# Six score tiles of forty moved from beside the second softmax to the projections, and ScalarE taking the moments of seven tiles

## The chip, the core and the metric

One core of one Trainium2 chip runs the whole program in one launch. The metric is the device time of an execution in microseconds. All times below are us unless they are marked ns.

## What is computed

Two residual blocks follow each other for 8 batches of 512 rows with 512 features. The first is gated cross attention with 16 heads of 32 features:

```python
Q = linear(layernorm(x), Wq, bq); K = linear(ctx, Wk, bk); V = linear(ctx, Wv, bv)   # split in 16 heads
scores = Q @ K.T / sqrt(32)
feats = stack([scores.mean((-2, -1)), scores.max(-1).mean(-1), softmax(scores).var(-1, ddof=1).mean(-1)])
t = exp(clip(mlp(feats), log(0.1), log(10)))          # one temperature per head
out = softmax(scores * sqrt(32) / (2 * t)) @ V
x = x + tanh(g_xattn) * linear(out, Wo, bo)
x = x + tanh(g_ffn) * ffn(layernorm(x))               # 512 -> 2048 -> 512, ternary weights, 8-bit activations
```

So each batch's scores are needed twice. A first softmax gives only features (the row maximum, and the variance of the probabilities), which give each head a temperature; a second softmax with that temperature gives the attention. For the variance of a row the kernel needs the sum and the sum of squares of its 512 exponentials.

## The kernel before, in words

The program is written by hand for five engines, each with its own stream and semaphores between them. It runs ten turns, `i` from -1 to 8 (`iterations`): turn `i` does part A of batch `i` (the first softmax), part B of batch `i - 1` (the second softmax, Wo, the feed-forward) and part P of batch `i + 1` (the projections K, V, Q). Turns 1 to 6 have all three; they are written once as a pair in a loop of three, and are called the steady turns here. Their `i` is a `Turn` object, that of the other turns a number.

**Part A** is 64 tiles of 128 rows by 512 keys, four for each head. One tile `k` takes a score product on TensorE (`score_a`, L1399, into one of four PSUM banks), a row maximum on VectorE (`row_max`, L969), an exp on ScalarE (`first_exp`, L759, into one of three slots of `etile`), and a pass of row statistics on VectorE (`row_stat`, L979). `tile_a` has VectorE do the maximum of `k` and then the statistics of `k - 2`. `late_exp(b, k)` has ScalarE do the exp of `k - 1`, and, where tile `k - 2` is one of ScalarE's own, its square:

```python
                if k >= E_LATE:
                    first_exp(b, k - E_LATE)
                if k > E_LATE and by_act(b, k - E_LATE - 1):
                    square(b, k - E_LATE - 1)
```

A tile of ScalarE's own (`by_act`) has no pass of VectorE: the exp sums its row into the accumulator, and a Square activation with an accumulator (`square`, L769) sums the squares. `stats_by_act` (L986 to L989) then brings these two sums into the form that the other tiles' statistics have. Before the change only the last twelve tiles of turn 7 are such tiles. After its 64 tiles a turn computes the features (`features`, L1026 to L1040), whose small MLP gives the temperature.

**Where the tiles stand** is a plan: `A_PLAN` for the steady turns, `A_PLAN_0` and `A_PLAN_7` for turns 0 and 7. Its first number is how many tiles go beside the second softmax, which runs in 16 sets (`set_tiles` deals them out as two or three to a set); the 16 numbers after it are how many go to each of 16 points beside the projections (`dense_tiles`): points 0 to 3 are the four products for K, 4 to 7 those of Wo, 8 to 11 those of V, 12 to 15 those of Q. All engines walk the same plan in the same order.

**A set** (`score_b` L1405, `second_exp` L791, `values` L1418, `denominators` L1429) is four transposed score products in two alternating banks, four exps, and four products each for the values and the denominators of the set before; after every fourth set VectorE copies and transposes the result (`normalise`, L1008 to L1018), and after sets 8 and 13 it does the statistics of two tiles of x (`stat_x`, L1127).

**A projection** is 12 products (13 with a bias row) into one bank (`split_product`, L1378, L1381), with the point's first tile ahead of them and the others spread among them. What stands where, in a steady turn, at V and Q:

- TensorE: V products 0 to 2 with their tiles, the tiles of point 11 alone, then a wait until the banks of the X transposes and of V products 0 to 2 are free (`drained`), then Q products 0 to 3; the fourth V product comes later, in the feed-forward.
- ScalarE (`v_out`): for each of V products 0 to 2 the tiles of its point and then the copy out of the bank (L850, which frees it); then the tiles of point 11; then for each Q product its tiles and two copies (`qk_out`, L820, L824).
- VectorE: the tiles of point 8, then the norm of the residual (`norm_residual`, L1054), the tiles of point 9, then the quantisation of the feed-forward's input (`quantise_x`, L1059 to L1065), then the tiles of points 10 to 15, then the features.

Beside Wo, VectorE adds each product to the residual (`residual`, L1099) and takes its statistics (L1047). In the feed-forward, 128 rows at a time, VectorE takes maxima and quantises (`scale_h`, `quantise_h`, L1165 to L1182), TensorE transposes and multiplies (L1592, L1581, L1616).

Of the kernel before, what the change touches and what calls it, by code (L numbers as in the profile page):

```python
# [22 lines left out]
ALU = mybir.AluOpType  # L23
ACT = mybir.ActivationFunctionType
AX = mybir.AxisListType
# [3 lines left out]
H, DK = 16, 32  # L29
HID = 2048  # L30
DH = 64
T = S // P
C = D // P
KC = HID // P
NB = HID // S
G4 = P // DK
# [10 lines left out]
SETS = C * T  # L47


A_PLAN = (40, (2, 2, 2, 2, 1, 1, 1, 1, 1, 1, 1, 1, 2, 2, 2, 2))  # L50
A_PLAN_0 = (28, (3, 3, 3, 3, 0, 0, 0, 0, 3, 3, 3, 3, 3, 3, 3, 3))
A_HEAD = 4
A_PLAN_7 = (48, (3, 3, 3, 3, 2, 2, 0, 0, 0, 0, 0, 0, 0, 0, 0, 0))
# [4 lines left out]
A_BANKS, E_SLOTS, E_LATE, S_LATE = 4, 3, 1, 2  # L58
EARLY = A_BANKS


def by_act(i, k):

    return isinstance(i, int) and (i == 7 and k >= H * T - 3 * T)


BY_ACT = sum(by_act(7, k) for k in range(H * T))
assert all(sets + sum(dense) == H * T for sets, dense in (A_PLAN_0, A_PLAN, A_PLAN_7))

LINKS_NORM, LINKS_W, LINKS_M, LINKS_F = 3 * C, 6, 11, 5 * T  # L70
# [109 lines left out]
def nth(b, per, k):  # L180


    return (b + 1) * per + k
# [30 lines left out]
def stages(i):  # L214

    if isinstance(i, int):
        return 0 <= i < B, 1 <= i <= B, i + 1 < B
    return True, True, True


def flamingo_kernel(nc, x, ctxT, g_xattn, g_ffn, WqT, bq, WkT, bk, WvT, bv, WoT, bo,
                    w1T, b1, w2T, b2, w3T, b3, f1T, f2T, out):
    with ExitStack() as ctx:
        def sb(name, shape, dt=F32):
            return ctx.enter_context(nc.sbuf_tensor(name, shape, dt))

        def sem(name):
            return ctx.enter_context(nc.semaphore(name))
# [38 lines left out]
        etile = sb("etile", [P, E_SLOTS, S])  # L267
# [39 lines left out]
        stat = sb("stat", [P, H * T, 6])  # L307
# [4 lines left out]
        feat = sb("feat", [P, 3, H])  # L312
# [50 lines left out]
        def per_batch(name, events):  # L363
            s = sem(name)
            per[name] = (s, events)
            return s
# [3 lines left out]
        a_exp = per_batch("a_exp", H * T)  # L370
        a_stat = per_batch("a_stat", H * T)
        squared, act_link = sem("squared"), sem("act_link")
# [37 lines left out]
        def slot_of(n):  # L410
            return (n % G4) * C + n // G4

        def a_plan(i):
            return {0: A_PLAN_0, 7: A_PLAN_7}[i] if isinstance(i, int) else A_PLAN

# [319 lines left out]
        def _(act):  # L735
# [16 lines left out]
            def first_exp(b, k):  # L752
                n, t = k // T, k % T
                act_waits.wait_ge(a_max, nth(b, H * T, k + 1))
                act_waits.wait_ge(a_stat, nth(b, H * T, max(0, k + 1 - E_SLOTS)))
                if k >= E_SLOTS and by_act(b, k - E_SLOTS):
                    act_waits.wait_ge(squared, squares_by(b, k - E_SLOTS))
                at = slot_of(n) * T + t
                nc.scalar.activation(etile[:, k % E_SLOTS, :], a_ps[k % A_BANKS][:, :], ACT.Exp,  # L759
                                     bias=nmax[:, slot_of(n), t:t + 1], scale=1.0,  # L760
                                     accum_out=stat[:, at, 1:2] if by_act(b, k) else None).then_inc(a_exp, 1)

            def squares_by(b, k):
                return sum(by_act(b, n) for n in range(k + 1))

            def square(b, k):
                at = slot_of(k // T) * T + k % T
                act_waits.wait_ge(a_exp, nth(b, H * T, k + 1))
                nc.scalar.activation(etile[:, k % E_SLOTS, :], etile[:, k % E_SLOTS, :], ACT.Square,  # L769
                                     accum_out=stat[:, at, 2:3]).then_inc(squared, 1)  # L770

            def late_exp(b, k):
                if k >= E_LATE:
# [3 lines that stand above are left out]
                if k == H * T - 1:  # L777
                    for late in range(H * T - E_LATE, H * T):
                        first_exp(b, late)
                    for late in range(H * T - E_LATE - 1, H * T):  # L780
                        if by_act(b, late):
                            square(b, late)
# [163 lines left out]
        def _(dve):  # L946
            dve_waits = Waits(dve, stood)
            vec = nc.vector
# [23 lines left out]
            def row_stat(b, k):  # L972
                if by_act(b, k):
                    return
                covered = 1
                while k + covered < H * T and by_act(b, k + covered):
                    covered += 1
                dve_waits.wait_ge(a_exp, nth(b, H * T, k + 1))
                vec.bn_stats(stat[:, slot_of(k // T) * T + k % T, :], etile[:, k % E_SLOTS, :]).then_inc(a_stat, covered)  # L979

            def stats_by_act(i):
                by_tile = stat[:, :, :].rearrange("p (h t) f -> p h t f", t=T)
                own = by_tile[:, 2 * C - 1::C, :, :]
                mean, mean_too, rest = (own[:, :, :, f] for f in (1, 4, 5))
                dve_waits.wait_ge(squared, BY_ACT)
                vec.tensor_scalar(mean, mean, 1.0 / S, None, ALU.mult).then_inc(act_link, 1)  # L986
                dve_waits.wait_ge(act_link, 1)
                vec.tensor_copy(mean_too, mean)
                vec.scalar_tensor_tensor(out=rest, in0=mean, scalar=-float(S), in1=mean,  # L989
                                         op0=ALU.mult, op1=ALU.mult).then_inc(act_link, 1)  # L990
                dve_waits.wait_ge(act_link, 2)

            def tile_a(b, k, looked=False):

                if not looked:
                    row_max(b, k)
                if k >= S_LATE:
                    row_stat(b, k - S_LATE)
# [22 lines left out]
            def features(b, par):  # L1021

                c = Chain(dve_waits, m_link, LINKS_M, b)
                dve_waits.wait_ge(a_stat, nth(b, H * T, H * T))
                total, diff, square, inv = (mstep[:, k, :] for k in range(4))
                c.link(vec.tensor_tensor(total, stat[:, :, 1], stat[:, :, 4], ALU.add))  # L1026
                c.link(vec.tensor_tensor(diff, stat[:, :, 1], stat[:, :, 4], ALU.subtract))
                c.link(vec.tensor_tensor(diff, diff, diff, ALU.mult))
                c.link(vec.tensor_tensor(square, stat[:, :, 2], stat[:, :, 5], ALU.add))
                c.link(vec.scalar_tensor_tensor(out=square, in0=diff, scalar=S / 4.0, in1=square,  # L1030
                                                op0=ALU.mult, op1=ALU.add))
                c.link(vec.tensor_tensor(total, total, total, ALU.mult))
                c.link(vec.reciprocal(inv, total))
                c.link(vec.tensor_tensor(square, square, inv, ALU.mult))
                c.link(vec.tensor_tensor(qkprod[:, :], qksum[par][:, 0:C], qksum[par][:, C:2 * C], ALU.mult))
                c.link(vec.tensor_tensor(feat[:, 0, :].rearrange("p (g c) -> p g c", g=G4),
                                         qkprod[:, :].unsqueeze(1).broadcast_to([P, G4, C]),
                                         qmask[:, :].unsqueeze(2).broadcast_to([P, G4, C]), ALU.mult))
                c.link(vec.tensor_reduce(feat[:, 1, :], nmax[:, :, :], AX.X, ALU.add))
                vec.tensor_reduce(feat[:, 2, :], square.rearrange("p (h t) -> p h t", t=T), AX.X, ALU.add) \  # L1040
                    .then_inc(feat_done, 1)
                c.end()

# [206 lines left out]
            def body(i, par):  # L1250
                has_a, has_b, has_p = stages(i)
# [27 lines left out]
                if has_b and has_p:  # L1279
                    c = Chain(dve_waits, w_link, LINKS_W, i - 1)  # L1280
                elif has_b:
                    c = Chain(dve_waits, end_link, LINKS_END, i - 8)
# [33 lines left out]
                for late in range(H * T - S_LATE, H * T) if has_a else ():  # L1316
                    row_stat(i, late)
                if second:
                    dve_waits.wait_ge(tern_pool, 2)
                if has_a and isinstance(i, int) and i == 7:  # L1320
                    stats_by_act(i)
                if has_a:
                    features(i, par)
# [21 lines left out]
                if has_b:  # L1345
                    result(i, T - 1)

            iterations(dve, dve_waits, body)


# [361 lines left out]
```

## Time and profile before

| what | value |
|---|---|
| three runs | median 1365.51 us (1363.05 to 1365.74) |
| the profiled execution | 1362.88 us, of which the span from first to last instruction 1360.9 us |
| TensorE matmuls | 1185.5 us busy, 87% of the span |
| VectorE | 1097.6 us, 81% |
| ScalarE | 932.9 us, 69% |
| GpSimd | 424.0 us, 31% |
| mean granted TensorE clock | 0.959 of full speed |
| row maxima (L969), x512 | 345.5 us busy on VectorE |
| row statistics (L979), x500 | 339.9 us busy on VectorE |
| first exps (L759), x512 | 369.4 us busy on ScalarE |

How to read it: the profile shows one execution. Shares are averages over stages with different limits, so a stage is read by itself. An instruction's time runs from its start to its last write, and the next one on the same engine may start before that, so what two neighbouring instructions cost is the distance of their starts. The bracket behind a row of the timeline is the engine's idle time before it, and whose work ended that.

### The profile page before, as it was taken

Reading aid. Unit: us, or ns where it says so; the run is one execution under the profiler, and the core shown is the slowest. Engines: PE = TensorE matmul, PEld = TensorE weight load, DVE = VectorE, ACT = ScalarE, POOL = GpSimd, SP = SyncE. Lnnn points to the kernel's source line nnn. Section 1 sums busy time; section 2 is a strip of 40 time slices with the busy share of each in tenths; the row PEclk is TensorE's granted clock in tenths of the full one; section 3 lists DMA queues with packets and bytes.
Section 4 is the critical chain, followed back from the end, with each engine's and each line's share of the span. In section 5 each row is a group of like instructions: output and inputs, shape, how many; then the busy total and the mean of one; then the engine's idle time right before and its main releaser. Section 6 shows DMA issues by size and latency. Waiting matters only on the chain.

```text
span 1360.9 us, 23535 instructions
## 1 busy us (share of the span) xinstructions
PE 1185.5 (87%) x6684; PEld 438.3 (32%) x6684; DVE 1097.6 (81%) x2051; ACT 932.9 (69%) x1568; POOL 424.0 (31%) x403
## 2 busy tenths in 40 slices
PE   5736669999999989999999989999999999959988
PEld 2202221244214431244214441244214441224234
DVE  7299679988798969988798969988798979985156
ACT  5464579855896659856896759856795759865833
POOL 4279474520244104520245104520245100210120
PEclk9857879999999999999999999999999999979989
DMA  8710221122212211122212211122212110000000
GB/s 296 233 49 14 63 63 34 46 47 55 71 48 48 47 50 32 48 47 55 71 48 48 47 49 33 48 47 55 71 48 48 43 36 32 1 0 33 32 0 31
DMA packets 35473, 73.70 MB, mean 54 GB/s; under 512 B 7952, under 2 KB 7952, under 8 KB 34832
## 3 DMA queue, kind: packets, MB, share of 16 engines
q1 hardware_dynamic: 35344, 72.13, 18.2%
q8 instruction: 62, 1.02, 0.3%
q14 instruction: 67, 0.55, 0.1%
HBM read 38.39 MB, written 8.39 MB: 34 GB/s over the span
## 4 chain that ended last, share of the span: by engine, by line
PE 50%; DVE 27%; issue 10%; ACT 9%; POOL 1%; SPq 1%; DMA 1%; DVEq 1%; ACTq 0%; POOLq 0%
PE b_ps L1378 10%; DVE stat L979 7%; DVE nmax L969 6%; PE o_ps L1616 6%; PE o_ps L1378 5%; PE o_ps L1418 4%; ACT region L791 4%; PE b_ps L1405 4%; PE z_ps L1378 4%; PE a_ps L1399 4%; ACT etile L759 3%; DVE hmax L1165 2%; PE z_ps L1616 2%; PE z_ps L1429 2%; PE b_ps L1581 2%
## 5 line engine op out<-in xcount | busy, mean ns | idle before, releaser
L759 ACT ACTIVATE etile<-a_ps,nmax 128x512 f32<-128x512 f32 x512 | 369.4, 733 | 141.2 <-DVE nmax L969 141.0
L791 ACT ACTIVATE region<-b_ps,inv2t 128x512 f32<-128x512 f32 x512 | 354.7, 758 | 49.1 <-PE b_ps L1405 45.0
L969 DVE TENSOR_REDUCE nmax<-a_ps 128x1 f32<-128x512 f32 x512 | 345.5, 677 | 45.1 <-PE a_ps L1399 41.4
L979 DVE BATCH_NORM_STATS2 stat<-etile 128x6 f32<-128x512 f32 x500 | 339.9, 683 | 12.5 <-ACT etile L759 12.1
L1399 PE MATMUL a_ps<-kst,qst 96*128 96x512 f16 x512 | 201.4, 398 | 58.7 <-ACT etile L759 44.4
L1405 PE MATMUL b_ps<-qst,kst 97*128 97x512 f16 x512 | 192.6, 388 | 20.9 <-DVE region L1191 7.7
L1418 PE MATMUL o_ps<-region,vbuf 128*32 128x512 f32 x1024 | 137.9, 606 | 12.4 <-ACT region L791 7.1
L1429 PE MATMUL z_ps<-region,ones 128*32 128x512 f32 x1024 | 136.2, 604 | 8.4 <-DVE region L1011 8.4
L1405 PEld LDWEIGHTS b_ps<-qst,kst 97*128 97x128 f16 x512 | 49.1, 96 | 290.0 <-ACT region L791 258.9
L669 POOL TENSOR_TENSOR region<-region 128x512 f16<-128x512 f32 x64 | 76.4, 1194 | 202.5 <-ACT region L824 202.3
L625 POOL TENSOR_TENSOR region<-region 128x512 f32<-128x512 f32 x32 | 40.9, 1278 | 287.3 <-DVE region L1018 287.3
L1165 DVE TENSOR_REDUCE hmax<-region 128x1 f32<-128x512 f32 x128 | 82.1, 680 | 12.7 <-ACT region L902 11.4
L598 POOL CAST c_hi<-cin 128x512 f16<-128x512 f32 x28 | 17.1, 611 | 241.3 <-DMA cin<-in_ctxT_dram 240.7
L1399 PEld LDWEIGHTS a_ps<-kst,qst 96*128 96x128 f16 x512 | 50.8, 100 | 108.4 <-ACT etile L759 58.4
L1616 PE MATMUL o_ps<-f,region 128*128 128x512 fp8e4 x352 | 79.6, 379 | 0.0
L1581 PE MATMUL b_ps<-f,region 128*128 128x512 fp8e4 x256 | 62.2, 380 | 14.3 <-DVE region L1191 11.7
L902 ACT ACTIVATE region<-b_ps,xmax 128x512 f32<-128x512 f32 x64 | 43.5, 689 | 25.9 <-PE b_ps L1581 25.5
L646 POOL TENSOR_SCALAR cin<-cin,mv,rstd 128x512 f32<-128x512 f32 x28 | 58.0, 2080 | 2.8 <-POOL rstd L637 2.6
L912 ACT ACTIVATE region<-b_ps 128x1024 f16<-128x1024 f16 x31 | 31.7, 1023 | 31.6 <-PE b_ps L1592 30.9
L1008 DVE TENSOR_SCALAR region<-o_ps 128x512 f32<-128x512 f32 x32 | 21.8, 680 | 37.0 <-PE o_ps L1418 37.0
L635 POOL TENSOR_SCALAR rstd<-mv 128x2 f32<-128x2 f32 (+1 forms) x25 | 5.8, 232 | 136.7 <-DVE mv L1304 52.4
L1616 PEld LDWEIGHTS o_ps<-f,region 128*128 128x128 f16 x352 | 33.8, 98 | 38.0 <-issue 1.1
(313 smaller groups left out, 2001.7 us busy)
## 6 DMA issues: line engine op xcount, KB each, us to landing
kst<-region SPq DMA_DIRECT2D x96, 128.0 KB, 2.3
qst<-region SPq DMA_DIRECT2D x96, 128.0 KB, 2.3
xres<-in_x_dram SPq DMA_DIRECT2D x8, 1024.0 KB, 5.6
out_dram<-xres SPq DMA_DIRECT2D x32, 256.0 KB, 2.1
cin<-in_ctxT_dram SPq DMA_DIRECT2D x30, 256.0 KB, 2.7
cin<-in_x_dram SPq DMA_DIRECT2D x28, 256.0 KB, 2.6
kst<-in_f1T_dram SPq DMA_DIRECT2D x2, 1024.0 KB, 12.1
qst<-in_f2T_dram SPq DMA_DIRECT2D x2, 1024.0 KB, 11.0
```

Of the source, the lines that this page charges most:

```text
L759: nc.scalar.activation(etile[:, k % E_SLOTS, :], a_ps[k % A_BANKS][:, :], ACT.Exp, bias=nmax[:, slot_of(n), t:t + 1], scale=1.0, accum_out ...
L791: nc.scalar.activation(probs[:, (s + 1) % 2, g, :], b_ps[g % 2][:, :], ACT.Exp, scale=inv2t[:, slot:slot + 1]).then_inc(b_exp, 1)
L969: vec.tensor_reduce(nmax[:, slot_of(k // T), k % T:k % T + 1], a_ps[k % A_BANKS][:, :], AX.X, ALU.max, negate=True).then_inc(a_max, 1)
L979: vec.bn_stats(stat[:, slot_of(k // T) * T + k % T, :], etile[:, k % E_SLOTS, :]).then_inc(a_stat, covered)
L1165: ins = vec.tensor_reduce(hmax[:, n:n + 1], hbuf[t % 2][:, n * S:(n + 1) * S], AX.X, ALU.max, apply_absolute_value=True)
L1378: ins = mat(mm_ps[bank_n][:, :], left[l](c), right[r](c), start=(c, l, r) == pairs[0], stop=bias is None and (c, l, r) == pairs[-1])
L1399: mat(a_ps[k % A_BANKS][:, :], qst[par][0:SHIFT, slot, t * P:(t + 1) * P], kst[par][0:SHIFT, slot, :], start=True, stop=True).then_inc(a_f ...
L1405: mat(b_ps[g % 2][:, :], kst[par][0:SHIFT + 1, slot, k * P:(k + 1) * P], qst[par][0:SHIFT + 1, slot, :], start=True, stop=True).then_inc(b ...
L1418: ins = mat(o_ps[g * DK:(g + 1) * DK, :], vbuf[par][:, k, n * DK:(n + 1) * DK], probs[:, (s + 1) % 2, g, :], start=k == 0, stop=k == T - 1)
L1429: ins = mat(z_ps[g * DK:(g + 1) * DK, :], ones32[:, 0:DK], probs[:, (s + 1) % 2, g, :], start=k == 0, stop=k == T - 1)
L1581: ins = mat(mm_ps[bank_n][:, :], xqT[:, c, t * P:(t + 1) * P], f1[:, c, n * S:(n + 1) * S], start=c == 0, stop=c == C - 1)
L1616: ins = mat(mm_ps[bank_n][:, :], hT[t % 2][:, k, :], f2[:, k, :], start=k == 0, stop=k == KC - 1)
```

## The change

The plan of the steady turns puts 34 tiles instead of 40 beside the second softmax. Of the 16 points, those of Wo get two tiles instead of one, those of V two, two, two and one instead of one each, and the last of Q one instead of two. In the steady turns tiles 43, 45, 47, 49, 51, 53 and 55 become ScalarE's own: the exp accumulates, a square follows, the pass of VectorE is left out, and `stats_by_act` runs ahead of the features. So that such tiles can be addressed with one step, `stat` is now stored by tile number `k` instead of by slot, and the last sum of the features reads it in that order. Turns 0 and 7 keep their plans.

```diff
-A_PLAN = (40, (2, 2, 2, 2, 1, 1, 1, 1, 1, 1, 1, 1, 2, 2, 2, 2))
+A_PLAN = (34, (2, 2, 2, 2, 2, 2, 2, 2, 2, 2, 2, 1, 2, 2, 2, 1))
...
+def act_tiles(i):
+
+    if isinstance(i, int):
+        return range(H * T - 3 * T, H * T) if i == 7 else range(0)
+    return range(43, 57, 2)
+
+
 def by_act(i, k):
-
-    return isinstance(i, int) and (i == 7 and k >= H * T - 3 * T)
-
-
-BY_ACT = sum(by_act(7, k) for k in range(H * T))
+    return k in act_tiles(i)
...
-                at = slot_of(n) * T + t
                 nc.scalar.activation(etile[:, k % E_SLOTS, :], a_ps[k % A_BANKS][:, :], ACT.Exp,
                                      bias=nmax[:, slot_of(n), t:t + 1], scale=1.0,
-                                     accum_out=stat[:, at, 1:2] if by_act(b, k) else None).then_inc(a_exp, 1)
+                                     accum_out=stat[:, k, 1:2] if by_act(b, k) else None).then_inc(a_exp, 1)
 
             def squares_by(b, k):
-                return sum(by_act(b, n) for n in range(k + 1))
+                steady = len(act_tiles(Turn(1, 0)))
+                return (b - 1 if b != 7 else 6) * steady + len([n for n in act_tiles(b) if n <= k])
...
-                                     accum_out=stat[:, at, 2:3]).then_inc(squared, 1)
+                                     accum_out=stat[:, k, 2:3]).then_inc(squared, 1)
...
-                vec.bn_stats(stat[:, slot_of(k // T) * T + k % T, :], etile[:, k % E_SLOTS, :]).then_inc(a_stat, covered)
+                vec.bn_stats(stat[:, k, :], etile[:, k % E_SLOTS, :]).then_inc(a_stat, covered)
 
             def stats_by_act(i):
-                by_tile = stat[:, :, :].rearrange("p (h t) f -> p h t f", t=T)
-                own = by_tile[:, 2 * C - 1::C, :, :]
-                mean, mean_too, rest = (own[:, :, :, f] for f in (1, 4, 5))
-                dve_waits.wait_ge(squared, BY_ACT)
+                own = act_tiles(i)
+                mean, mean_too, rest = (stat[:, own.start:own.stop:own.step, f] for f in (1, 4, 5))
+                steady, before = len(act_tiles(Turn(1, 0))), i - 1 if not isinstance(i, int) else 6
+                link = before * 2
+                dve_waits.wait_ge(squared, before * steady + len(own))
                 vec.tensor_scalar(mean, mean, 1.0 / S, None, ALU.mult).then_inc(act_link, 1)
-                dve_waits.wait_ge(act_link, 1)
+                dve_waits.wait_ge(act_link, link + 1)
...
-                vec.tensor_reduce(feat[:, 2, :], square.rearrange("p (h t) -> p h t", t=T), AX.X, ALU.add) \
+                vec.tensor_reduce(feat[:, 2, :].rearrange("p (g c) -> p c g", g=G4),
+                                  square.rearrange("p (c g t) -> p c g t", g=G4, t=T), AX.X, ALU.add) \
...
-                if has_a and isinstance(i, int) and i == 7:
+                if has_a and len(act_tiles(i)) > 0:
                     stats_by_act(i)
```

## Rows read from the trace of the kernel before

**Rows 1.** Busy time by stage (sets, Wo, V); columns: window, length, each engine, PEclk.

```profile
352.00:412.00 60.00, 56.15 (x347) 11.76 (x342) 55.63 (x100) 56.69 (x98) 29.25 (x29) 1.00 0.18 58
424.30:436.40 12.10, 12.06 (x57) 5.48 (x57) 8.36 (x14) 3.89 (x7) 5.52 (x6) 1.00 0.58 131
438.20:448.50 10.30, 9.53 (x48) 4.17 (x45) 9.47 (x22) 6.20 (x9) 1.28 (x2) 1.00 0.01 2
```

**Rows 2.** Timeline of TensorE in the sets; columns: start, length, instruction, idle time before.

```profile
356.01 0.39 PE L1405 MATMUL b_ps<-qst,kst 97*128 97x512 f16 x1
...
357.76 0.39 PE L1405 MATMUL b_ps<-qst,kst 97*128 97x512 f16 x1
...
361.49 0.39 PE L1405 MATMUL b_ps<-qst,kst 97*128 97x512 f16 x1
...
384.53 1.06 PE L1429 MATMUL z_ps<-region,ones 128*32 128x512 f32 x8 [1.41 <-DVE region L1011]
...
410.16 1.07 PE L1418 MATMUL o_ps<-region,vbuf 128*32 128x512 f32 x8 [0.93 <-ACT region L791]
```

**Rows 3.** Timeline of ScalarE in the sets.

```profile
386.43 0.69 ACT L759 ACTIVATE etile<-a_ps,nmax 128x512 f32<-128x512 f32 x1 [1.70 <-DVE nmax L969]
...
408.24 0.71 ACT L791 ACTIVATE region<-b_ps,inv2t 128x512 f32<-128x512 f32 x1
408.82 0.71 ACT L759 ACTIVATE etile<-a_ps,nmax 128x512 f32<-128x512 f32 x1
```

**Rows 4.** Timeline of VectorE beside V.

```profile
439.05 0.66 DVE L969 TENSOR_REDUCE nmax<-a_ps 128x1 f32<-128x512 f32 x1
...
440.73 1.91 DVE L1054 TENSOR_SCALAR region<-xres,mv,rstd 128x512 f32<-128x512 f32 x4 [0.43 <-POOL rstd L637]
442.76 0.69 DVE L969 TENSOR_REDUCE nmax<-a_ps 128x1 f32<-128x512 f32 x1
...
443.97 2.27 DVE L1059 TENSOR_REDUCE xmax<-region 128x4 f32<-128x2048 f32 x1
...
448.62 0.68 DVE L969 TENSOR_REDUCE nmax<-a_ps 128x1 f32<-128x512 f32 x1
```

**Rows 5.** Timeline of ScalarE in turn 7, a square and the exp after it.

```profile
1196.10 0.63 ACT L769 ACTIVATE etile<-etile 128x512 f32<-128x512 f32 x1
...
1196.71 0.68 ACT L759 ACTIVATE etile<-a_ps,nmax 128x512 f32<-128x512 f32 x1
```

**Rows 6.** Timeline of ScalarE beside V, the third copy and the exp behind it.

```profile
447.55 0.60 ACT L850 ACTIVATE vbuf<-o_ps 128x512 f32<-128x512 f32 x1 [1.85 <-PE o_ps L1381]
449.41 0.69 ACT L759 ACTIVATE etile<-a_ps,nmax 128x512 f32<-128x512 f32 x1 [1.27 <-DVE nmax L969]
```

**Rows 7.** Timeline of TensorE, the first tile of V and the first of Q.

```profile
438.26 0.39 PE L1399 MATMUL a_ps<-kst,qst 96*128 96x512 f16 x1
...
448.50 0.39 PE L1399 MATMUL a_ps<-kst,qst 96*128 96x512 f16 x1 [0.77 <-ACT vbuf L850]
```

**Rows 8.** Timeline of VectorE, a turn's last maximum, and `stats_by_act` in turn 7.

```profile
461.45 0.69 DVE L969 TENSOR_REDUCE nmax<-a_ps 128x1 f32<-128x512 f32 x1 [0.23 <-PE a_ps L1399]
...
1215.66 0.17 DVE L986 TENSOR_SCALAR stat<-stat 128x12 f32<-128x12 f32 x1
```

**Rows 9.** Timeline of TensorE in turns 0 and 8, two gaps.

```profile
165.93 0.38 PE L1399 MATMUL a_ps<-kst,qst 96*128 96x512 f16 x1 [2.97 <-ACT region L840]
...
1319.42 1.01 PE L1542 MATMUL b_ps<-ident,region 128*128 128x128 f16 x8 [4.47 <-DVE region L1091]
1321.23 1.01 PE L1581 MATMUL o_ps<-f,region 128*128 128x512 fp8e4 x2 [0.80 <-ACT region L856]
```

**Rows 10.** Busy time in stretches after those gaps; PEclk is the third column from the end.

```profile
165.00:170.00 5.00, 4.07 (x19) 1.88 (x20) 3.65 (x7) 3.04 (x6) 0.00 (x0) 1.00 0.00 0
1318.00:1318.50 0.50, 0.00 (x0) 0.00 (x0) 0.43 (x4) 0.00 (x0) 0.00 (x0) 0.63 0.00 0
1325.00:1325.50 0.50, 0.50 (x4) 0.26 (x3) 0.43 (x3) 0.50 (x1) 0.00 (x0) 1.00 0.00 0
```

More of the change, by code:

```diff
@@ L757, in first_exp @@
                     act_waits.wait_ge(squared, squares_by(b, k - E_SLOTS))
-                at = slot_of(n) * T + t
                 nc.scalar.activation(etile[:, k % E_SLOTS, :], a_ps[k % A_BANKS][:, :], ACT.Exp,
                                      bias=nmax[:, slot_of(n), t:t + 1], scale=1.0,
-                                     accum_out=stat[:, at, 1:2] if by_act(b, k) else None).then_inc(a_exp, 1)
+                                     accum_out=stat[:, k, 1:2] if by_act(b, k) else None).then_inc(a_exp, 1)
             def squares_by(b, k):
-                return sum(by_act(b, n) for n in range(k + 1))
+                steady = len(act_tiles(Turn(1, 0)))
+                return (b - 1 if b != 7 else 6) * steady + len([n for n in act_tiles(b) if n <= k])
             def square(b, k):
-                at = slot_of(k // T) * T + k % T
                 act_waits.wait_ge(a_exp, nth(b, H * T, k + 1))
                 nc.scalar.activation(etile[:, k % E_SLOTS, :], etile[:, k % E_SLOTS, :], ACT.Square,
-                                     accum_out=stat[:, at, 2:3]).then_inc(squared, 1)
+                                     accum_out=stat[:, k, 2:3]).then_inc(squared, 1)
             def late_exp(b, k):
@@ L990, in stats_by_act @@
                                          op0=ALU.mult, op1=ALU.mult).then_inc(act_link, 1)
-                dve_waits.wait_ge(act_link, 2)
+                dve_waits.wait_ge(act_link, link + 2)
             def tile_a(b, k, looked=False):
```

## The prediction

> **What bounds the kernel now.** I read the chain of waits first (it runs mostly over TensorE, then VectorE, through the projections, the score products and the row statistics), then the busy time by stage of one steady turn, and then the engines' timelines where two of them are nearly full. Six of the ten turns are steady and repeat to within about a microsecond, so I work out one turn and multiply by six; the other four keep their plans.
>
> Sets (second softmax). Three engines are full at once [rows 1]: of 60 us TensorE is busy 56.2, ScalarE 56.7, VectorE 55.6. TensorE alone would be faster: half a set with one tile takes 1.75 us (356.01 to 357.76), so a set with two tiles takes 3.50, and the three-tile set from 357.76 takes 3.73 [rows 2]; a tile costs 0.22 there. Forty tiles alternate two and three. From set 3 to set 15 that makes 7 x 3.73 + 6 x 3.50 = 47.1 us, but the trace needs 51.5 (357.76 to 410.16, less the 0.93 of idle time before that row). Of the 4.4 lost, 1.41 is a wait for VectorE at 384.53; most of the rest is ScalarE: exps follow each other at 0.57 us (408.24, 408.82), and set 3 to 15 issue 52 + 33 = 85 of them, 48.5 us, plus its own wait of 1.70 for a maximum [rows 3]. So here ScalarE sets the pace, and TensorE is close behind it.
>
> Projections. TensorE is the bound beside K and Wo (12.06 of 12.10 busy); ScalarE has 8 us to spare beside Wo, VectorE 3.7 [rows 1]. Beside V VectorE is nearly full, 9.5 of 10.3 us: there the residual's norm and its quantisation stand between the tiles.
>
> **The change, part by part, for one steady turn.**
>
> 1. *Six tiles fewer in the sets.* Set 3 to 15 then hold 28 tiles: 11 x 3.50 + 2 x 3.73 = 46.0 us on TensorE, 80 x 0.57 = 45.6 on ScalarE. VectorE's wait at 384.53 stays: the o copy, the two x statistics, a tile and the z transpose come in the same order, and TensorE asks 0.2 earlier, so 1.6. The wait of 0.93 at the end halves to about 0.4, as ScalarE is no longer behind. That is 48.0 for 52.4 (357.76 to 410.16). Two engines at 98% cost something: 0.03 to 0.1 us per set, say 0.4. **-4.0** (from -3.0, if each two-tile set keeps a wait of 0.1, to -4.6).
>
> 2. *Four tiles more beside Wo.* TensorE is the bound, so 4 x 0.22 = **+0.9**. VectorE gets four maxima and one statistic more, 5 x 0.6 = 3.0 us (a tile's pair takes 443.97 - 442.76 = 1.21 [rows 4]) into 3.7 of idle time; it stays in step. ScalarE gets its squares here and beside V: seven a turn at 0.61 with the accumulator's read [rows 5], 4.3 us, in idle time, except one (part 3). Without that cover each would cost its 0.61.
>
> 3. *Three tiles more beside V.* Here order matters more than load. TensorE may start Q only when the copies of V products 0 to 2 have freed their banks (`drained`). Today ScalarE meets before the third copy only the exp of tile 53; the copy starts at 447.55 and TensorE goes on at 448.50, after 0.77 of idle time. The exp that has to wait for VectorE (449.41, 1.27 idle) comes *behind* the copy [rows 6, 7]. Now point 10 holds two tiles, 54 and 55, so the call for 55 puts the exp of 54 and the square of 53 *ahead* of the copy; and the maximum of 54 stands on VectorE behind `quantise_x`. Counted from the start of V's first tile (438.26 [rows 7]), with durations from [rows 4]: maximum of 50 at 0.8; statistic 48 and maximum 51 to 2.6; norm (440.73 to 442.76) 2.0, to 4.6; a pair and a maximum (52, 50, 53), 1.8, to 6.4; quantisation (443.97 to 448.62) 4.65, to 11.1; the maximum of 54 starts there, its exp 0.8 later (448.62 to 449.41) at 11.9, the square at 12.4, the copy at 13.1, and TensorE goes on 0.95 after a copy starts (447.55 to 448.50): 14.0. TensorE has its own work done at 10.24 - 0.77 + 3 x 0.22 = 10.1, so it stands for **3.9 us** instead of 0.77, and Q begins 14.0 - 10.24 = **+3.8** later (from +3.2, if the square's part overlaps, to +4.4, if one more pair gets ahead). Behind that wait stand all of Q's products and tiles 57 to 63, and so VectorE, which idles until they come.
>
> 4. *One tile fewer beside Q*: **-0.2**.
>
> 5. *The tail.* Today the last maximum (461.45) falls inside Q's last product [rows 8]. Tile 63 then opens that product, some 7 x 0.22 = 1.5 us earlier, but its exp waits for the copies of the third Q product; the three small operations of `stats_by_act` take some 0.17 each (1215.66 in the last turn that has them today [rows 8]), 0.5 together. Their wait for `squared` is met: the last square is three tiles old. Features and the MLP move by 0 to -1.0; I take **-0.4**. The new step 7 of `squared` adds only register work under running instructions, and the store by k and the strided sum cost nothing: same instructions, same sizes. No DMA and nothing on SP or POOL is moved.
>
> 6. *The clock.* After a 4.47 us gap of TensorE (before 1319.42 [rows 9]) the granted clock fell from 1.00 to 0.5, the lower of the two levels (1.2 instead of 2.4 GHz), in the half microsecond from 1318.0, some 3.2 us into the gap; it was back at 1.00 by 1325.0 [rows 10], after 3.7 us of steady work from 1321.23. A gap of 2.97 us (before 165.93) left it at 1.00 in the whole stretch after. The new gap, 3.9, is nearer to the one that fell. 3.7 us at half rate lose 1.85; bounds 0 (no fall) and 2.8 (from the first matmul at 1319.42 to 1325, half lost). I take **+1.8**. Nothing returns it: VectorE and ScalarE wait for Q's tiles.
> The Trainium skill, "TensorE: Matmul & The Clock Gate", section "HAM oscillation — how this bites in real kernels", says that waits between batches of matmuls that are long enough put the engine back to half rate, paid anew at each of them. The rows agree; by that rule the price comes six times, by the shorter gap of the rows never.
>
> Sum: -4.0 + 0.9 + 3.8 - 0.2 - 0.4 + 1.8 = +1.9 a turn, **+11 us** in six. Against the profiled execution (1362.9, span 1360.9) that is 1374; it lies 2.6 below the median of the runs shown, 1365.5, so against that 1376. About 0.2% (2.7 us) is what a measurement of this kernel can tell from no change.
>
> **The rivals.**
>
> *A: the stand before Q is short and the offload pays (faster).* If the copy of V's third product got its turn before VectorE is through quantising, the sum is -4.0 + 0.9 + 0.7 (three tiles) - 0.2 - 0.4 = -3.0 a turn, 1365.5 - 18 = 1348. It decides at the start of Q: from 3.3 us of idle time there downward, with the clock at 1.00, the sum is a gain that can be measured. For it: ScalarE's spare time [rows 1]. Against: ScalarE runs in order, and the exp of 54 cannot precede a maximum that stands behind 4.65 us of quantisation [rows 4].
> The Trainium skill, "Perfetto Trace Analysis", section "Optimizing Scalar/DVE Operations", says that with VectorE saturated, offloading to ScalarE may make sense; that rule speaks for this outcome, and the stage beside V bears out its premise [rows 1]. Chance 0.12.
>
> *B: the stand is there, the clock does not fall (about no change).* Sum +0.1 a turn, 1366, within 1361 to 1369 by the bounds of parts 1 and 3. For it: the gap of 2.97 us that cost nothing [rows 9, 10]; 3.9 is only 0.7 longer than the 3.2 at which the other fell. Chance 0.17.
>
> *C: more is lost than forecast.* The set stage gives back only 3.0 and the low clock takes 2.8: -3.0 + 0.9 + 3.8 - 0.2 - 0.4 + 2.8 = +3.9, 1389. Chance 0.05.
>
> *D: the change moves no work* is ruled out by the plan's numbers.
>
> **How the numbers follow.** Forecast 0.66, from 1368 to 1385 by its own bounds. The range 1362 to 1387 takes in the forecast and most of B and leaves out A and the end of C, some 0.17. Faster by over 0.2%: A and a third of B, 0.17. Within 0.2%: half of B and the low end of the forecast, 0.12. Slower: 0.71.
>
> **What would show it.** Right: TensorE's wait for the V copy grows from 0.77 to near 3.9 us in each of six turns, with ScalarE waiting just before for the maximum of tile 54; granted clock below 1.00 in the first Q products of most steady turns; the stretch from set 3 to set 15 near 48.4 us, with few waits for ScalarE's second exps; Wo's four products 0.9 us longer. Wrong: a stand below 3.3 us (A), a clock of 1.00 throughout (B), or a set stage that gives more than 5 us, which would put the whole near no change even with the stand.

## The result, and the profile after

The changed kernel takes 1379.69 us, the median of four runs (1378.73 to 1383.81); the kernel before, run beside it, 1365.24 (1363.05 to 1365.74). The ratio is 1.0115, 95% interval 1.0091 to 1.0139: slower, by 14.45 us or 2.4 us in each of the six steady turns. The prediction said 1376.0, from 1362 to 1387, with 0.71 on slower.

The profiled execution is the longest of the four, 1383.81 us (span 1381.8). The waits of TensorE in it show one line that grew by more than 1 us, that for the V copy, from 4.5 us in six waits to 23.3 (the columns are the sum, the count and the longest). Before:

```profile
PE a_ps L1399 <- ACT vbuf L850: 4.5, 6, 0.8
```

After:

```profile
PE a_ps L1403 <- ACT etile L761: 44.7, 24, 10.4
PE a_ps L1403 <- ACT vbuf L852: 23.3, 6, 3.9
PE z_ps L1433 <- DVE region L1014: 9.3, 6, 1.6
PE o_ps L1422 <- ACT region L793: 6.6, 9, 0.9
```

The second line of these is the stand ahead of Q, the time that TensorE is idle there, one for each steady turn. Its one turn that the prediction works in, told by VectorE from the maximum of tile 50 to that of tile 54:

```profile
440.08 0.66 DVE L971 TENSOR_REDUCE nmax<-a_ps 128x1 f32<-128x512 f32 x1
...
441.84 1.91 DVE L1058 TENSOR_SCALAR region<-xres,mv,rstd 128x512 f32<-128x512 f32 x4
...
445.67 2.28 DVE L1063 TENSOR_REDUCE xmax<-region 128x4 f32<-128x2048 f32 x1
...
450.32 0.68 DVE L971 TENSOR_REDUCE nmax<-a_ps 128x1 f32<-128x512 f32 x1
...
456.91 0.69 DVE L971 TENSOR_REDUCE nmax<-a_ps 128x1 f32<-128x512 f32 x1 [2.29 <-PE a_ps L1403]
```

ScalarE in the same stretch: the exp of tile 54, the square of 53, the third V copy.

```profile
447.05 0.21 ACT L761 ACTIVATION_READ_ACCUMULATOR etile<-a_ps,nmax 128x1 f32 x1
451.19 0.69 ACT L761 ACTIVATE etile<-a_ps,nmax 128x512 f32<-128x512 f32 x1 [3.93 <-DVE nmax L971]
451.77 0.62 ACT L771 ACTIVATE etile<-etile 128x512 f32<-128x512 f32 x1
452.29 0.19 ACT L771 ACTIVATION_READ_ACCUMULATOR etile<-etile 128x1 f32 x1
452.38 0.59 ACT L852 ACTIVATE vbuf<-o_ps 128x512 f32<-128x512 f32 x1
```

And TensorE, the first tile of V, the first of Q, and the next of Q:

```profile
439.28 0.39 PE L1403 MATMUL a_ps<-kst,qst 96*128 96x512 f16 x1
...
453.28 0.60 PE L1403 MATMUL a_ps<-kst,qst 96*128 96x512 f16 x1 [3.88 <-ACT vbuf L852]
...
456.24 0.63 PE L1403 MATMUL a_ps<-kst,qst 96*128 96x512 f16 x1
```

Before, the copy waited only for its own product and TensorE for 0.77 us [rows 6, 7]. Now ScalarE is idle for 3.93 us, until 451.19, though the third product is ready in its bank from about 449.2: the exp of tile 54 stands ahead of the copy, and VectorE reaches that maximum only after the quantisation. When TensorE goes on, a product's row reads 0.60 to 0.63 instead of 0.38 or 0.39. The busy time by short stretches shows why (PEclk is the third column from the end):

```profile
449.30:451.30 2.00, 0.11 (x1) 0.00 (x0) 2.00 (x5) 0.11 (x1) 0.00 (x0) 1.00 0.00 0
451.30:452.30 1.00, 0.00 (x0) 0.00 (x0) 1.00 (x3) 1.00 (x3) 0.00 (x0) 0.57 0.00 0
...
457.00:458.00 1.00, 1.00 (x4) 0.34 (x3) 1.00 (x2) 0.00 (x0) 0.00 (x0) 0.50 0.00 0
458.00:459.00 1.00, 1.00 (x6) 0.42 (x5) 0.20 (x1) 0.00 (x0) 0.00 (x0) 0.87 0.00 0
459.00:460.00 1.00, 1.00 (x6) 0.46 (x5) 0.83 (x2) 0.97 (x3) 0.00 (x0) 1.00 0.00 0
```

TensorE stopped at 449.40 (453.28 less 3.88). The granted clock fell to half, 1.2 GHz, during the stand, and came back to 2.4 GHz only between 458 and 459, when TensorE had worked for about 5 us again.

Where the time lies, as means over the steady turns 2 to 6 of each profiled execution, before, after and in the experiments that follow. A stage is the distance between first products on TensorE's timeline: the sets from the first values product to K, the last column from the first feed-forward product to the next values product. K is 12.3 in all; X, the transposes between Wo and V, is 2.02 but where it is given. The turns need not repeat exactly: after's Q stages run from 14.96 to 16.28 us, and its sets take 59.0 us in turns 3 and 5 but 57.2 in turns 2, 4 and 6, with an idle time of TensorE in the first set that the profile puts down to no other engine.

| kernel | sets | Wo | V | Q | Q's end to sets | turn | median, ratio to before |
|---|---|---|---|---|---|---|---|
| before | 61.38 | 11.88 | 10.23 | 13.83 | 41.96 | 153.64 | |
| after | 57.90 | 12.77 | 14.11 | 15.78 | 41.87 | 156.77 | 1379.69, 1.0115 |
| e1_order | 57.76 | 12.77 | 10.65 | 14.55 | 42.14 | 152.22 | 1357.29, 0.9932 |
| e2_copy_first | 57.92 | 12.76 | 11.27 | 13.91 | 42.19 | 152.41 | 1357.32, 0.9932 |
| e5_fill | 57.84 | 12.77 | V and Q 27.61 | | 41.88 | 154.46 | 1369.50, 1.0027 |
| e3_plan_alone (X 2.45) | 57.63 | 12.77 | 14.96 | 15.50 | 41.30 | 156.96 | 1384.23, 1.0149 |
| e4_act_alone | 61.47 | 11.89 | 10.20 | 13.83 | 42.43 | 154.16 | 1369.56, 1.0028 |
| e6_36 | 58.57 | 12.77 | 10.21 | 13.71 | 41.82 | 151.45 | 1353.92, 0.9924 |
| e7_35 | 58.12 | 12.77 | 10.45 | 14.88 | 42.16 | 152.76 | 1358.52, 0.9966 |
| e8_36_dve (X 2.46) | 58.55 | 12.77 | 10.20 | 15.11 | 41.31 | 152.73 | 1359.65, 0.9962 |

### The profile page after: what moved, and what is told of

Its sections match the earlier page's. It is cut to its first block, busy times and chain, and to the rows that moved or that the text cites. A ratio compares the mean times of both kernels' runs of the same rounds, so it can differ in the third digit from the quotient of the medians.

```text
span 1381.8 us, 23739 instructions
## 1 busy us (share of the span) xinstructions
PE 1195.5 (87%) x6684; PEld 442.0 (32%) x6684; DVE 1080.0 (78%) x2027; ACT 964.8 (70%) x1694; POOL 422.6 (31%) x403
## 4 chain that ended last, share of the span: by engine, by line
PE 56%; DVE 27%; issue 8%; ACT 5%; POOL 1%; SPq 1%; DMA 1%; DVEq 1%; ACTq 0%; POOLq 0%
PE b_ps L1382 8%; PE o_ps L1422 7%; PE b_ps L1409 7%; PE z_ps L1433 6%; DVE stat L981 6%; PE o_ps L1620 5%; PE a_ps L1403 5%; DVE nmax L971 5%; PE z_ps L1382 5%; PE o_ps L1382 3%; DVE hmax L1169 2%; PE z_ps L1620 2%; PE b_ps L1585 2%; PE b_ps L1596 2%; ACT etile L761 2%
## 5 line engine op out<-in xcount | busy, mean ns | idle before, releaser
L761 ACT ACTIVATE etile<-a_ps,nmax 128x512 f32<-128x512 f32 x512 | 354.2, 704 | 138.8 <-DVE nmax L971 138.6
L793 ACT ACTIVATE region<-b_ps,inv2t 128x512 f32<-128x512 f32 x512 | 333.8, 707 | 59.9 <-PE b_ps L1409 55.1
L981 DVE BATCH_NORM_STATS2 stat<-etile 128x6 f32<-128x512 f32 x458 | 311.7, 683 | 14.2 <-ACT etile L761 14.2
L904 ACT ACTIVATE region<-b_ps,xmax 128x512 f32<-128x512 f32 x64 | 43.5, 689 | 25.8 <-PE b_ps L1585 25.5
```

The source lines that it names most:

```text
L793: nc.scalar.activation(probs[:, (s + 1) % 2, g, :], b_ps[g % 2][:, :], ACT.Exp, scale=inv2t[:, slot:slot + 1]).then_inc(b_exp, 1)
L981: vec.bn_stats(stat[:, k, :], etile[:, k % E_SLOTS, :]).then_inc(a_stat, covered)
```

## The experiments

The theory: the loss is one of order, the third V copy behind an exp that waits for the maximum of tile 54, and the low clock that follows. Its main rival: it is load, the six tiles and the squares being more than the projections can hide.

### The stand taken away in two ways

**e1_order** moves one tile from point 10 to point 11, behind the copy:

```diff
-A_PLAN = (34, (2, 2, 2, 2, 2, 2, 2, 2, 2, 2, 2, 1, 2, 2, 2, 1))
+A_PLAN = (34, (2, 2, 2, 2, 2, 2, 2, 2, 2, 2, 1, 2, 2, 2, 2, 1))
```

> The changed kernel with one number moved: point 10 gets one tile (54) and point 11 two (55, 56), so that ScalarE meets the third V copy ahead of the exp of tile 54. Same tiles beside the sets, same seven tiles by ScalarE. Theory (the copy stood behind an exp that waited for the quantisation, and the stand cost the clock too): TensorE's wait for the V copies falls from 23.3 us in all to about 4.5, Q stays at full clock, and a turn is 3.6 shorter in the sets, 0.9 + 0.7 longer beside Wo and V, 0.2 + 0.1 shorter after: -2.3 a turn, 1351 us. Rival (the squares overload ScalarE, or the projections cannot carry the six tiles): the order of two tiles changes little, 1376 to 1381.

**e2_copy_first** keeps after's plan and lets ScalarE do the third copy ahead of both tiles of its point (in `v_out`):

```diff
-                        if t < T - 1 or not (has_b and has_p):
+                        late = has_b and has_p and t == T - 2
+                        if not late and (t < T - 1 or not (has_b and has_p)):
...
+                        if late:
+                            tiles_a(C + T + t)
```

> The changed kernel's plan and squares, but on ScalarE the third V copy comes ahead of both tiles of its point. Theory: the stand goes here too, but the exp of 53 now waits for the third V product, and tile 57 at the head of Q for it, so some 0.5 us a turn worse than with one tile moved: 1354 us, wait before Q about 1.2 us a turn, clock 1.00. Rival (ScalarE's load or the projections): 1376 to 1381.

Measured: 1357.29 (ratio 0.9932, 0.9915 to 0.9948) and 1357.32 (0.9932, 0.9915 to 0.9948). Each turns a loss of 14 us into a gain of 9, with the same tiles and the same squares, so load as the cause of the loss falls: what costs is where the copy stands. Both gain less than expected, 1351 and 1354. The waits of TensorE in e1_order, in the turn that is shown above for after, say where most of the rest is:

```profile
447.29 0.39 PE L1403 MATMUL a_ps<-kst,qst 96*128 96x512 f16 x1 [0.51 <-ACT vbuf L852]
449.31 0.39 PE L1403 MATMUL a_ps<-kst,qst 96*128 96x512 f16 x1 [0.33 <-ACT etile L761]
456.00 0.40 PE L1546 MATMUL b_ps<-ident,region 128*128 128x128 f16 x4 [1.31 <-ACT region L826]
```

The maximum of 54 still stands behind the quantisation, so tile 58, which takes the bank of tile 54, waits 0.33 for its exp, and Q's transposes 1.31 (0.86 in after) for ScalarE's copy. In e2_copy_first ScalarE waits for the third product with the exp of tile 53 behind it:

```profile
446.10 0.60 ACT L853 ACTIVATE vbuf<-o_ps 128x512 f32<-128x512 f32 x1 [2.65 <-PE o_ps L1388]
446.59 0.68 ACT L761 ACTIVATE etile<-a_ps,nmax 128x512 f32<-128x512 f32 x1
```

and Q's first tile, 57, which takes the bank of tile 53, waits for that exp:

```profile
447.42 0.39 PE L1406 MATMUL a_ps<-kst,qst 96*128 96x512 f16 x1 [1.14 <-ACT etile L761]
```

In one turn of each of these two traces the clock also fell in the feed-forward, and Q's end to sets took 43.6 and 43.5 us instead of 41.7 to 41.9 (see the last section). That is in the means of the table; whether the other executions have it was not traced.

### The clock alone

**e5_fill** leaves after's stand and gives TensorE 16 products to do in it, into the bank that Q's first product then clears:

```diff
+FILL = 16
...
+                if has_b and has_p:
+                    bank_n = take(i, "Q", 0)
+                    for n in range(FILL):
+                        mat(mm_ps[bank_n][:, :], w_hi["q"][:, 0, 0:P], w_hi["q"][:, 1, :], start=True, stop=True)
```

> The changed kernel with 16 idle products (512 columns, into the bank of the first Q product, which overwrites them) ahead of the wait before Q. The wait itself stays. Theory: 16 x 0.216 = 3.5 of the 3.9 us are filled, the granted clock stays at 1.00, Q takes 13.6 us instead of 15.0 to 16.3, and the kernel gains 6 x 2.0 = 12 us: 1368. Rival (the longer Q has another cause, such as VectorE or ScalarE behind): 1378 to 1381, Q as long as before.

```profile
448.79 3.62 PE L1564 MATMUL z_ps<-wq_hi 128*128 128x512 f16 x16
452.83 0.39 PE L1404 MATMUL a_ps<-kst,qst 96*128 96x512 f16 x1 [0.42 <-ACT vbuf L853]
```

Measured: 1369.5 (1.0027, 1.0016 to 1.0039). The first tile of Q starts 14.01 us after V's first (452.83 - 438.82), as in after, but at 0.39. The granted clock is 1.00 from here to the end of Q:

```profile
452.00:458.00 6.00, 5.58 (x26) 2.35 (x25) 4.41 (x8) 4.81 (x13) 0.42 (x1) 1.00 0.00 0
458.00:466.00 8.00, 7.14 (x45) 3.63 (x44) 5.81 (x10) 6.12 (x14) 2.33 (x3) 1.00 0.01 2
```

V and Q together take 27.6 us in all six turns, where after's six take 29.76 on average. So the low clock was 1.0115 - 1.0027 = 0.9% of the time, 12 us or 2.0 a turn (2.15 by the stages; the interval of after's ratio alone is some 3 us to either side), and the stand itself, against e1_order, 1.0027 - 0.9932 = 0.95%, 13 us. The kernel with the stand and the full clock is 0.3% slower than before, 3.7 us: that is the case of rival B, which gave +0.1 a turn, and the clock makes most of the difference between it and the 14.45 us of after.

### The two halves of the change by themselves

**e3_plan_alone** has the plan without ScalarE's moments: VectorE does all statistics of the steady turns.

```diff
-    return range(43, 57, 2)
+    return range(0)
...
-                link = before * 2
+                link = before * 2 if steady else 0
```

> Only the first half of the change: the new plan, with all row statistics of the steady turns by VectorE (no squares, no stats_by_act there). Theory: VectorE falls behind beside Wo (8 tile pairs 9.7, additions and their statistics 5.1, in 12.8 us: 2 us late) and has two statistics more ahead of the quantisation (1.2), so the stand before Q grows from 3.9 by 3.2 less the square (0.6) to about 6.5 us, and a turn costs some 2.6 us more than in the changed kernel: 1395 us. Rival (ScalarE's squares are what the changed kernel lost by): faster than the changed kernel, under 1375.

**e4_act_alone** has the moments without the plan:

```diff
-A_PLAN = (34, (2, 2, 2, 2, 2, 2, 2, 2, 2, 2, 2, 1, 2, 2, 2, 1))
+A_PLAN = (40, (2, 2, 2, 2, 1, 1, 1, 1, 1, 1, 1, 1, 2, 2, 2, 2))
```

> Only the second half of the change: the plan of the kernel before (40 tiles beside the sets), with tiles 43 to 55 in odd numbers by ScalarE. Theory: the time came from the plan, and VectorE is paced by TensorE's tiles after Q begins; the V copy does not stand behind a late exp, so no change within 3 us, 1363 to 1367. Rival (the squares overload ScalarE): slower by more than 6 us.

Measured: 1384.23 (1.0149, 1.0132 to 1.0167) and 1369.56 (1.0028, 1.0014 to 1.0041). The plan makes the stand, and alone it makes a longer one:

```profile
456.03 0.61 PE L1403 MATMUL a_ps<-kst,qst 96*128 96x512 f16 x1 [4.80 <-ACT vbuf L852]
```

VectorE then does two statistics ahead of the norm and two ahead of the quantisation, where after has one each. So the moments take 0.9 us off the stand, and 0.3% (4.6 us) off the whole, by the medians of two runs and of four. The 1395 expected for e3_plan_alone was too much: V grew by 0.85, but Q (15.50) is no longer than in after, so the longer stand cost no more clock, and from Q's end to the sets the turn is 0.57 shorter.

The moments alone were to change nothing. They lost 0.28%. The wait of TensorE that grew lies in the feed-forward of the same turn, from 0.19 at this place before:

```profile
473.64 1.06 PE L1596 MATMUL b_ps<-ident,region 128*128 128x128 f16 x16 [0.65 <-DVE region L1186]
```

Where tile 63 comes as late as before, VectorE's last statistics end Q's stage, and the three operations of `stats_by_act` stand on its way to the features and to the feed-forward's quantisation behind them:

```profile
464.08 0.15 DVE L989 TENSOR_SCALAR stat<-stat 128x7 f32<-128x7 f32 x1
464.27 0.17 DVE L991 COPY stat<-stat 128x7 f32<-128x7 f32 x1
464.35 0.17 DVE L992 SCALAR_TENSOR_TENSOR stat<-stat 128x7 f32<-128x7 f32 x1
```

From the start of the last statistics to the feed-forward's first maximum VectorE takes 6.55 us (462.29 to 468.84) for 6.09 before (462.06 to 468.15). From Q's end to the sets the turn is 0.47 longer, in six turns 2.8 us; the median moved by 3.7. The profiled execution (1366.03) is the shortest of ten that reach 1374.41, so what is read here speaks for the 2.8 us, and not for what makes the others longer. The kernels that leave the three operations out bear it out: e3_plan_alone is 0.57 shorter there than after, and e8_36_dve, below, 0.51 shorter than e6_36.

### A plan by the theory

If the lateness of tile 54's maximum is the cause, fewer tiles ahead of the quantisation should take the rest of the waits away. **e6_36** puts one tile at each of points 8 to 10 and two at point 11; **e7_35** puts two at point 8:

```diff
-A_PLAN = (34, (2, 2, 2, 2, 2, 2, 2, 2, 2, 2, 2, 1, 2, 2, 2, 1))
+A_PLAN = (36, (2, 2, 2, 2, 2, 2, 2, 2, 1, 1, 1, 2, 2, 2, 2, 1))
```

```diff
-A_PLAN = (34, (2, 2, 2, 2, 2, 2, 2, 2, 2, 2, 2, 1, 2, 2, 2, 1))
+A_PLAN = (35, (2, 2, 2, 2, 2, 2, 2, 2, 2, 1, 1, 2, 2, 2, 2, 1))
```

> The plan (36, (2,2,2,2, 2,2,2,2, 1,1,1,2, 2,2,2,1)), squares as in the change: four tiles fewer beside the sets than before, one tile at each of points 8 to 10, two behind the third copy. Theory: the quantisation begins at 5.1 us after V's first tile instead of 6.4, the maximum of 54 at 9.8, so neither the copy nor tile 58 waits for it; the wait before Q is 0.5 to 0.8 us and the waits for exps in Q (5 us in all with one number moved) are gone: sets -3.4, Wo +0.9, V +0.2, Q -0.2, tail -0.1, so -2.6 a turn, 1350 us. Rival (what e1_order lost against the theory is the squares' load on ScalarE in Q): no better than e1_order, 1357.

> The plan (35, (2,2,2,2, 2,2,2,2, 2,1,1,2, 2,2,2,1)), squares as in the change. Theory: tile 51 is ScalarE's, so point 8 holds one maximum more but the quantisation still begins at 5.2; like e6_36 within 2 us, 1350. Rival as there: 1357.

Measured: 1353.92 (0.9924, 0.9911 to 0.9937), the lowest median of the study, though its ratio cannot be told from those of e1_order and e2_copy_first, whose intervals overlap with its own; and 1358.52 (0.9966, 0.9954 to 0.9978), a miss. So the whole does not decide against the rival, that the squares load ScalarE in Q. The stage does: with the same seven squares Q takes 13.71, with one tile fewer than before for 13.83. In e6_36 TensorE's waits of the turn beside V and Q are close to those of before (0.77 and 0.86); the maximum of 54 comes 9.8 us after V's first tile (446.70 - 436.93) instead of 11.0:

```profile
447.17 0.39 PE L1403 MATMUL a_ps<-kst,qst 96*128 96x512 f16 x1 [0.55 <-ACT vbuf L852]
...
455.01 0.40 PE L1546 MATMUL b_ps<-ident,region 128*128 128x128 f16 x4 [0.94 <-ACT region L826]
```

In e7_35 it comes at 11.2 again. VectorE is asked for a statistic ahead of the norm whose exp ScalarE does only after its copies of the X transposes, and waits:

```profile
439.52 0.69 DVE L981 BATCH_NORM_STATS2 stat<-etile 128x6 f32<-128x512 f32 x1 [0.66 <-ACT etile L761]
```

and TensorE meets the waits of e1_order:

```profile
446.74 0.39 PE L1403 MATMUL a_ps<-kst,qst 96*128 96x512 f16 x1 [0.61 <-ACT vbuf L852]
449.02 0.39 PE L1403 MATMUL a_ps<-kst,qst 96*128 96x512 f16 x1 [0.60 <-ACT etile L761]
455.71 0.40 PE L1546 MATMUL b_ps<-ident,region 128*128 128x128 f16 x4 [1.30 <-ACT region L826]
```

**e8_36_dve** asks whether the moments are still worth something in the good order: e6_36's plan with the edit of e3_plan_alone.

> The plan of 36 in the sets without ScalarE's moments: VectorE does all statistics of the steady turns again, so 7 passes of about 0.6 us a turn come back, the first of them beside Wo, which has some VectorE time to spare, four beside V. Theory (order decides, load comes second): the maximum of tile 54 still stands behind the copies, so TensorE never stands 3.9 us before Q; but VectorE is full beside V and the maximum of 54 comes later (by up to 2 us), so the tiles of Q wait for its exp: some 1 to 2 us a turn over the plan with moments, 1360 to 1366, near the kernel before. Rival (it is the load of VectorE that decides, and the order only an accident of this plan): the stand comes back in full, over 3 us before Q or at tile 58, with the clock falling: 1372 or more. Second rival (the moments are worth nothing once the order is right): 1354.

Measured: 1359.65 (0.9962, 0.9945 to 0.9979). No stand (V 10.20), but Q is 1.4 us longer, with the waits at the places where e1_order has them:

```profile
447.12 0.39 PE L1403 MATMUL a_ps<-kst,qst 96*128 96x512 f16 x1 [0.52 <-ACT vbuf L852]
449.18 0.39 PE L1403 MATMUL a_ps<-kst,qst 96*128 96x512 f16 x1 [0.37 <-ACT etile L761]
456.40 0.40 PE L1546 MATMUL b_ps<-ident,region 128*128 128x128 f16 x4 [1.84 <-ACT region L826]
```

So the moments are worth 0.9962 - 0.9924 = 0.4%, 5 us, much as in the bad order (e3_plan_alone against after: 0.3%). Both rivals of this run fall: the stand needs the order, and the load of VectorE costs by itself.

## Why the prediction was right, and where its sizes were off

**The stand (part 3)** was right to a tenth. Counted from 439.28, the norm, the quantisation, the maximum of 54, its exp, the copy and Q's first tile came at 2.6, 6.4, 11.0, 11.9, 13.1 and 14.0; predicted were 2.6, 6.4, 11.1, 11.9, 13.1 and 14.0. TensorE stood 3.88 for 3.9, and V took +3.9 for +3.8. e1_order and e2_copy_first show that the order is the cause.

**The clock (part 6)** fell in all six turns, so rival B is out, and it cost 2.0 a turn, by e5_fill's ratio and by after's Q stages (mean of six 15.64, less 13.83, plus the tile that left, 0.22), where I took 1.8; single turns lie between 1.3 and 2.7. I had 3.7 us of low clock, all after the stand; in the turn shown it lasted some 5 us into Q. That it would fall I took from the lengths of two gaps, 2.97 and 4.47 us, and this ground does not hold: in the turn shown it fell before the stand had lasted 2.97 us. The outcome was right, but the choice between B and the forecast was in part luck. The rule of the Trainium skill that the prediction quotes ("TensorE: Matmul & The Clock Gate", "HAM oscillation — how this bites in real kernels") would have the price paid at each gap, and the trace agrees: six stands, six falls.

**The sets (part 1)** gave less: -3.5 a turn (61.38 to 57.90) for -4.0. From set 3 to set 15, the stretch that part 1 works in, the turn shown has -3.35 (361.25 to 410.30, against 357.76 to 410.16), 0.65 less than forecast. Of that, 0.45 is the wait at the end, which was to halve because ScalarE would no longer be behind. It stayed at 0.85:

```profile
410.30 1.07 PE L1422 MATMUL o_ps<-region,vbuf 128*32 128x512 f32 x8 [0.85 <-ACT region L793]
```

It is not a lag that ScalarE carries through the stage: it had been idle, waiting for a maximum, 4 us before (0.43 ahead of its exp at 406.09). It is the wait for the last set's own exps, which take turns with those of the first softmax as before. The rest was near: the two-tile sets take 3.51 to 3.67, VectorE's wait is 1.56 for 1.6.

**Wo (part 2)** gave +0.89 for +0.9. **Q's tile (part 4)** was not measured by itself in after; in e6_36, which has the same tile less and no stand, Q is 0.12 shorter although its transposes wait 0.08 longer, which fits the 0.2. **The tail (part 5)** gave -0.1 for -0.4. The maximum of 63 no longer ends it, but the last passes wait for ScalarE's exps, which stand behind Q's copies, and `stats_by_act` takes its half microsecond:

```profile
468.99 1.28 DVE L981 BATCH_NORM_STATS2 stat<-etile 128x6 f32<-128x512 f32 x2 [0.54 <-ACT etile L761]
470.19 0.15 DVE L989 TENSOR_SCALAR stat<-stat 128x7 f32<-128x7 f32 x1
```

The measured terms, with that 0.2 as costed, sum to -3.5 + 0.9 + 3.9 + 2.0 - 0.2 - 0.1 = +3.0 a turn; the prediction had +1.9. Turns 2 to 6 of the profiled execution show +3.1, the medians +2.4, since after's profiled execution lies 4.1 above its median and that of before 2.4 below its own; how the other runs of after differ was not traced. One span in the prediction does not follow from its working: for rival B it gives 1361 to 1369, but the bounds of parts 1 and 3 add up to -1.1 to +1.7 a turn, 1359 to 1376.

**Rival A** was mis-sized too: with the stand gone I gave 1348, and e1_order and e2_copy_first run at 1357. Its sum ended with the stand and left out what the late exps of tiles 53 and 54 do to Q, whose tiles take their banks. With fewer tiles ahead of the quantisation these waits shrink, and e6_36 wins 10 us of the 18 forecast. The page that speaks for A (the Trainium skill, "Perfetto Trace Analysis", "Optimizing Scalar/DVE Operations") says that with VectorE saturated the offload may make sense, and the runs say when: with the plans of 36 and 34 tiles, which put more on VectorE beside Wo and V, it is worth some 5 us (e8_36_dve against e6_36, e3_plan_alone against after); with the plan of before it lost 3.7 (e4_act_alone). In after it was the order of the plan that lost.

## What to carry to other kernels

Where an engine that runs in order both empties PSUM banks and serves a pipeline, walk its instruction order up to the copy that frees the next stage's bank, and ask what each instruction ahead of it waits for; 8 us of spare time beside a stage say nothing about that. Price a wait on TensorE by the clock as well: here a stand of 3.9 us took another 2.0 in low clock behind it. When work is moved to a stage with room, try the plan that puts fewer tiles ahead of the latest producer before giving the change up: one number moved turned +1.2% into -0.7%; two tiles fewer ahead of the quantisation gave -0.8%, not to be told from it.

## What the runs showed that was not expected

- The clock fell at different lengths of idle time. In the 3.88 us stand the grant fell between 1.9 and 2.9 us after TensorE's last product (the stretch from 451.30 to 452.30, after 449.40), in the gap before 1319.42 some 3.2 us after it, and in the one of 2.97 us before 165.93 not at all [rows 9, 10]. And in one turn of e1_order it fell in the feed-forward while TensorE was at work, 1.7 us after the end of an idle time of 1.63, the longest in 10 us; the same idle time stands in the other five turns, where the clock stayed at 1.00 there:

```profile
1085.71 1.02 PE L1585 MATMUL b_ps<-f,region 128*128 128x512 fp8e4 x4 [1.63 <-DVE region L1195]
...
1086.00:1087.00 1.00, 1.00 (x9) 0.46 (x7) 1.00 (x3) 0.22 (x1) 0.00 (x0) 1.00 0.00 0
1088.00:1090.00 2.00, 2.00 (x13) 1.28 (x12) 1.73 (x7) 1.02 (x1) 0.00 (x0) 0.50 0.04 8
```

It cost that turn 1.7 us. e2_copy_first and e7_35 have one such turn each. The length of a gap alone does not tell what it costs.
- Idle products pay: 3.62 us of products with no use, put into the stand of e5_fill, took 12 us off the whole.
- A tile beside the sets has no one price. From 40 tiles to 34 the stage lost 3.5 us, 0.58 for a tile, near the distance of two exps (0.57) [rows 3] and well over TensorE's part of it, 0.22 [rows 2]. The two tiles that e6_36 puts back cost 0.67 there, 0.34 each, between the two.
- Three VectorE operations on 128 x 7 elements, half a microsecond, are seen whole in the turn of e4_act_alone (+0.52): they stand between the last statistics and the feed-forward's quantisation, which TensorE waits for.
